# Attention in a decoder layer: separate PSUM banks for maxima, projections and scores, and another order of a step

### What does this kernel compute?

```python
q = einsum('bsd,hdk->bhsk', layernorm(x), Wq)
k = einsum('bsd,hdk->bhsk', ctx, Wk); v = einsum('bsd,hdk->bhsk', ctx, Wv)
attn = einsum('bhsk,bhtk->bhst', q, k) / sqrt(16)
attn = where(mask == 0, -inf, attn)
o = einsum('bhst,bhtk->bhsk', softmax(attn), v)
x = x + einsum('bsd,ed->bse', o as (b, s, 256), Wo)
```

### What was edited?

The PSUM banks of the attention are dealt out anew: three for scores (each half as much as before, so 12 score pieces and 12 exponentials a step in place of 6), one for the projections, two for the maxima alone. The two halves of the key projection stand apart in the order, as do the three value projections, and the query projection stands between the halves. The 16 maxima are spread over the whole step, the first at its start. Keys and queries are reloaded in two halves of pairs of heads, each with its own semaphore, when the matching half of the scores is done. ScalarE's context split and VectorE's late routing piece are placed elsewhere. The computation is the same.

```diff
         psum = ctx.enter_context(nc.psum_tensor("psum_c", [P, 8, 512], F32))
-        SCORE, O, KV, MISC = 0, 4, 5, 7
+        SCORE, KV, O, MAX, MISC = 0, 3, 4, 5, 7
...
-        STEPS = 2 * len(ROWS)
+        STEPS = NG * len(ROWS)
+        BANKS = 3
         NC = len(ROWS)
...
-        max_t = psum[0:NH, O, NG * L:NG * L + L]
+        max_t = psum[0:NH, MAX + 1, CP:CP + L]
...
                 if has(m, p, -2):
-                    sp.wait_ge(kq_in[p], 16 * TURNS * m)
+                    for half in range(2):
+                        sp.wait_ge(kq_in[half][p], 16 * TURNS * m)
...
-                if has(m, p, -2):
-                    sp.wait_ge(pe_score, STEPS * (n - 1))
                 sp.wait_ge(k_out, 32 * (n + 1))
-                for i in range(TERMS):
-                    sp.dma_start(keys[p][PL * i:PL * (i + 1)].bitcast(F32),
-                                 key_turn[p, KEY_TERM[i]].rearrange("(r i) c -> i r c", i=PL)).then_inc(kq_in[p], 16)
...
-                sp.wait_ge(q_out, 32 * (n + 1))
-                for i in range(TERMS):
-                    for j in range(2):
-                        rows = slice(PL * i + DK * j, PL * i + DK * (j + 1))
-                        sp.dma_start(queries[p][rows, :, j * L:(j + 1) * L].bitcast(F32),
-                                     query_turn[p, QUERY_TERM[i]].rearrange("(r j d) l -> j d r l", j=2, d=DK)[j]
-                                     ).then_inc(kq_in[p], 16)
+                for half in range(2):
+                    if has(m, p, -2):
+                        sp.wait_ge(pe_score, STEPS * (n - 2) + STEPS // 2 * (half + 1))
+                    pairs = slice(PAIRS // 2 * half, PAIRS // 2 * (half + 1))
+                    for i in range(TERMS):
+                        sp.dma_start(keys[p][PL * i:PL * (i + 1), pairs].bitcast(F32),
+                                     key_turn[p, KEY_TERM[i]].rearrange("(r i) c -> i r c", i=PL)[:, pairs]
+                                     ).then_inc(kq_in[half][p], 16)
+                    if half == 0:
+                        sp.wait_ge(q_out, 32 * (n + 1))
+                    for i in range(TERMS):
+                        for j in range(2):
+                            rows = slice(PL * i + DK * j, PL * i + DK * (j + 1))
+                            sp.dma_start(queries[p][rows, pairs, j * L:(j + 1) * L].bitcast(F32),
+                                         query_turn[p, QUERY_TERM[i]].rearrange("(r j d) l -> j d r l", j=2, d=DK)[j][:, pairs]
+                                         ).then_inc(kq_in[half][p], 16)
...
-                for k in range(KD):
+                for k in ks:
                     cols = slice(k * P, (k + 1) * P)
+                    if k:
+                        pe.wait_ge(v_klo, KD * n + k)
+                    elif n:
+                        pe.wait_ge(act_v, NC * max(n - 1, 1))
                     for d in range(KD):
-                        last = split_product(psum[:, KV + k, 0:CP], w_hi[:, 0, d, cols], w_lo[:, 0, d, cols],
+                        last = split_product(psum[:, KV, 0:CP], w_hi[:, 0, d, cols], w_lo[:, 0, d, cols],
                                              ctx_hi[p][:, d, :], ctx_lo[p][:, d, :], d == 0, d == KD - 1)
                     last.then_inc(pe_k, 1)
...
+                if c:
+                    pe.wait_ge(act_v, NC * n + c)
+                elif n == 0:
+                    pe.wait_ge(v_klo, KD)
+                elif has(m, p, 1):
+                    pe.wait_ge(v_klo, KD * (n + 2))
                 else:
-                    pe.wait_ge(act_v, NC * n + 1)
+                    pe.wait_ge(act_v, NC * n)
                 start, rows = ROWS[c]
                 for d in range(KD):
...
             def max_scores(m, p, heads):
                 n = at(m, p)
...
-                    if h == 0:
-                        pe.wait_ge(kq_in[p], 16 * TURNS * (m + 1))
-                    if h < 2 and n == 0:
-                        pe.wait_ge(v_klo, 2 * KD)
-                    elif h < 2:
-                        pe.wait_ge(act_v, NC * n + 2 + h)
-                    else:
+                    if h % HEADS == 0:
+                        pe.wait_ge(kq_in[h // HEADS][p], 16 * TURNS * (m + 1))
+                    if n and h == 1:
+                        pe.wait_ge(v_shift, n)
+                    elif n or h > 1:
                         pe.wait_ge(v_max, NH * n + h - 1)
                     r, j = h // 2, h % 2
-                    pe.matmul(psum[0:L, KV + (h + 1) % 2, 0:CP], queries[p][:, r, j * L:(j + 1) * L],
+                    pe.matmul(psum[0:L, MAX + h % 2, 0:CP], queries[p][:, r, j * L:(j + 1) * L],
                               keys[p][:, r, :], start=True, stop=True).then_inc(pe_max, 1)
...
                 n = at(m, p)
                 pe.wait_ge(v_max, NH * (n + 1))
-                if has(m, p, -1):
-                    pe.wait_ge(act_o, n)
                 pe.transpose(max_t, row_max[:], ident[0:L, 0:L]).then_inc(pe_maxt, 1)
...
-                    last.then_inc(pe_score, 1)
+                if STEPS * n + u >= BANKS:
+                    pe.wait_ge(act_exp, STEPS * n + u - BANKS + 1)
+                out = psum[0:rows, SCORE + u % BANKS, :]
+                cols = slice(start, start + rows)
+                for j in range(2):
+                    pe.matmul(out[:, QW * j:QW * (j + 1)], keys[p][:, 2 * g + j, cols],
+                              queries[p][:, 2 * g + j, :], start=j == 0, stop=False)
+                if u == 0:
+                    pe.wait_ge(v_shift, n + 1)
+                pe.matmul(score_pairs(out), shift_w[:, g, cols],
+                          shift[p][:].rearrange("k (j l) -> k j l", j=2), start=False, stop=True
+                          ).then_inc(pe_score, 1)
...
@@ -1099,53 +1099,70 @@
             def sequence(m, p):
                 nxt = after(m, p, 1) if has(m, p, 1) else None
+                aft = after(m, p, 2) if has(m, p, 2) else None
                 prv = after(m, p, -1) if has(m, p, -1) else None
-                aft = after(m, p, 2) if has(m, p, 2) else None
+                def head(h):
+                    if nxt:
+                        max_scores(*nxt, [h])
+                head(0)
                 if aft:
-                    project_k(*aft)
+                    project_k(*aft, [0])
+                head(1)
+                if aft:
                     norm_transposes(*aft)
                 scores(m, p, 0)
                 if aft:
                     project_q(*aft)
                 scores(m, p, 1)
+                head(2)
+                if aft:
+                    project_k(*aft, [1])
+                head(3)
+                scores(m, p, 2)
                 if nxt:
                     project_v(*nxt, 0)
-                    project_v(*nxt, 1)
+                head(4)
+                scores(m, p, 3)
                 if prv:
                     o_transposes(*prv, bool(aft))
+                head(5)
+                scores(m, p, 4)
+                if nxt:
+                    project_v(*nxt, 1)
+                head(6)
                 routing.tensor_piece(pe, at(m, p), psum[:, O, :])
-                def head(h):
-                    if nxt:
-                        max_scores(*nxt, [h])
-                scores(m, p, 2, [0])
+                if not nxt:
+                    routing.gate(pe, 6, psum[:, KV, :])
+                scores(m, p, 5)
+                head(7)
                 if nxt:
                     project_v(*nxt, 2)
-                else:
-                    routing.gate(pe, 6, psum[:, KV, :])
-                head(0)
-                scores(m, p, 2, [1])
-                for half in range(2):
-                    head(1 + half)
-                    scores(m, p, 3, [half])
-                head(3)
-                mix_values(m, p, 0)
-                head(4)
+                scores(m, p, 6)
+                head(8)
+                scores(m, p, 7)
                 if prv:
                     on_transposes(*prv)
-                for half in range(4):
-                    head(5 + half)
-                    scores(m, p, 4 + half // 2, [half % 2])
-                for g in range(1, NG):
-                    head(7 + 2 * g)
-                    mix_values(m, p, g)
-                    head(8 + 2 * g)
-                    if g == 1 and not nxt:
-                        routing.rank(pe, 6, psum[:, KV + 1, :])
-                head(15)
+                head(9)
+                scores(m, p, 8)
+                scores(m, p, 9)
+                head(10)
+                scores(m, p, 10)
+                head(11)
+                scores(m, p, 11)
+                head(12)
+                mix_values(m, p, 0)
+                head(13)
+                mix_values(m, p, 1)
+                if not nxt:
+                    routing.rank(pe, 6, psum[:, MAX, :])
+                head(14)
                 if prv:
                     project_out(*prv)
+                head(15)
...
```

(137 more changed lines are left out.)

### What does the profiler show before the change?

How to read it: one execution, slowest core, us unless ns; L and a number is a source line. 1 busy time by engine, 2 the same in 40 slices (tenths; PEclk the granted TensorE clock), 3 DMA queues, 4 the chain that set the end, 5 groups by cost and what they waited for, 6 DMA issues and landing times. The chain is left out here.

```text
span 1301.3 us, 28020 instructions
## 1 busy us (share of the span) xinstructions
PE 1161.9 (89%) x9931; PEld 944.5 (73%) x9931; DVE 839.4 (65%) x2750; ACT 585.2 (45%) x1202; POOL 406.2 (31%) x352
## 2 busy tenths in 40 slices
PE   4888988898976999999999999999999537999992
PEld 2565765566554888888888888888888426999992
DVE  5878777866845567767777776877767332444441
ACT  2555555554531544554554454455444212444440
POOL 1133333332342212211332322232331522344442
PEclk9999999999996999999999999999999858999997
DMA  4899980000007697787779778778866379444444
GB/s 127 181 202 194 199 162 1 1 1 1 1 1 166 146 224 190 193 203 176 187 201 234 190 194 229 161 198 222 215 178 156 94 264 355 75 76 81 76 65 121
DMA packets 171532, 193.19 MB, mean 148 GB/s; under 512 B 56569, under 2 KB 158918, under 8 KB 171334
## 3 DMA queue, kind: packets, MB, share of 16 engines
q1 hardware_dynamic: 150886, 169.78, 52.7%
q0 software_dynamic: 12304, 14.10, 6.7%
q10 hardware_dynamic: 8208, 7.53, 2.1%
HBM read 126.94 MB, written 94.37 MB: 170 GB/s over the span
## 5 line engine op out<-in xcount | busy, mean ns | idle before, releaser
L1359 DVE CUSTOM_DVE_ANT_0 scored<-psum_c,bias_row 100x362 f32<-100x362 f32 x512 | 263.2, 533 | 89.8 <-PE psum_c L1016 80.1
L1205 ACT ACTIVATE probs<-psum_c 121x800 f32<-121x800 f32 (+1 forms) x192 | 160.9, 838 | 75.1 <-PE psum_c L1041 75.1
L1016 PE MATMUL psum_c<-keys,queries 96*100 96x362 f32 x512 | 177.0, 375 | 8.7 <-DMA queries<-query_turn 7.2
L1037 PE MATMUL psum_c<-queries,keys 96*121 96x256 f32 (+1 forms) x768 | 160.4, 290 | 0.0
L294 PE MATMUL psum_m<-u_t,w_in 128*128 128x400 f32 x320 | 129.6, 538 | 23.5 <-DVE acc L529 23.4
L1041 PE MATMUL psum_c<-shift,shift_w 116*121 116x400 f32 (+1 forms) x384 | 133.3, 347 | 0.8 <-DVE shift L1368 0.8
L2028 POOL DMA_INDIRECT acc_scratch<-y,x x57 | 88.2, 1547 | 143.4 <-DMA acc_scratch<-y,x 112.1
L1037 PEld LDWEIGHTS psum_c<-queries,keys 96*121 96x121 f32 (+1 forms) x768 | 129.7, 183 | 1.7
L1016 PEld LDWEIGHTS psum_c<-keys,queries 96*100 96x100 f32 x512 | 82.9, 167 | 47.1 <-DVE row_max L1359 28.6
L1278 POOL TENSOR_TENSOR ctx_lo<-ctx_raw,ctx_hi 128x724 fp32r<-128x724 f32 x32 | 55.9, 1747 | 170.2 <-ACT ctx_hi L1169 170.2
L294 PEld LDWEIGHTS psum_m<-u_t,w_in 128*128 128x128 f32 x320 | 58.3, 198 | 60.7 <-DVE acc L529 27.3
(11 more groups left out here) (222 smaller groups left out, 2629.3 us busy)
## 6 DMA issues: line engine op xcount, KB each, us to landing
keys<-key_turn SPq DMA_DIRECT2D x96, 362.0 KB, 5.6
slot_scratch<-in_empty SPq DMA_DIRECT2D x3, 8643.0 KB, 95.6
w_f<-split_scratch SPq DMA_DIRECT2D x8, 2048.0 KB, 17.4
key_turn<-k_hi SPq DMA_DIRECT2D x32, 362.0 KB, 4.9
key_turn<-k_lo SPq DMA_DIRECT2D x32, 362.0 KB, 6.3
ctx_raw<-in_ctx_t SPq DMA_DIRECT2D x32, 361.0 KB, 6.2
queries<-query_turn SPq DMA_DIRECT2D x192, 50.0 KB, 6.0
ws_raw<-in_w SPq DMA_DIRECT2D x16, 512.0 KB, 7.2
```

The costliest lines, as they stand in the source:

```text
L1016: pe.matmul(psum[0:L, KV + (h + 1) % 2, 0:CP], queries[p][:, r, j * L:(j + 1) * L], keys[p][:, r, :], start=True, stop=True).then_inc(pe_m ...
L1037: pe.matmul(out[:, QW * j:QW * (j + 1)], keys[p][:, 2 * g + j, cols], queries[p][:, 2 * g + j, :], start=j == 0, stop=False)
L1205: act.activation(probs[pr][0:rows, c, :].rearrange("p (a b) -> p a b", b=2 * L), score_pairs(psum[0:rows, first:first + 2, :].rearrange("p ...
L1359: dve.tensor_tensor_reduce(out=scored[h % 2][:], in0=psum[0:L, KV + (h + 1) % 2, 0:CP], in1=bias_row[:], scale=1.0, scalar=-3e38, op0=ALU. ...
```

### How long did it take before?

| what | value |
|---|---|
| time, median of 3 | 1302.62 us (1300.61 to 1303.26) |
| profiled execution | 1303.46 us, its span 1301.3 us |
| busy over the span: TensorE, VectorE, ScalarE, GpSimd | 1161.9, 839.4, 585.2, 406.2 us |
| busy from 450 to 1010 us (560 us), in the same order | 557.96, 410.46, 280.08, 149.04 us |
| granted TensorE clock from 450 to 1010 us | 1.00 |
| DMA share from 450 to 1010 us | 0.76 |
| VectorE's placement of the maxima (once a step, 32 in all) | first at 422.2 us, last at 1011.9 us |

### What did the forecast say?

PE was taken to bound the attention's 32 steps, 19.0 us apart; with the reload landing at 21.0 us, a step was put at 20.5 us, 1.5 us more over 31 steps, 46 us slower: 1349 us, range 1285 to 1390 us.

### What happened to the run time?

Run time went up by 2.6%.

The changed kernel takes 1336.19 us (1332.04 to 1341.03), the kernel before 1302.68 us in the same comparison: a ratio of 1.0262, 95% interval 1.0218 to 1.0305, or 33.5 us more.

The account below looks back on a forecast made before the run.

Parts of the forecast that it names:

- TensorE would stand before the first maximum in each step: Attention step's start: the reload lands at 21.0 us, beyond 18.2 and 19.0, so a step takes 20.5 us.
- The first terms of the sum: Reload chain: low keys' store issues near 6.4 us, lands 6.3 us later at 12.7; nine loads issue by 16.3 us.
- The last term: End of the reload chain: the last half-size load lands some 4.7 us after the issues, at 21.0 us.
- Own banks and a spread over the whole step can take back most: Maxima in attention: most of 1.2 us a step lost to VectorE returns; a step could come to about 18.2 us.
- stays off the path: ScalarE in attention: twelve half-size exponentials cost it more than six, but it is half idle and does not delay the step.

### Why the time was forecast well and its reason was not

**The time and its side were right.** 1349 us was forecast, in a range of 1285 to 1390 us; 1336.19 us was measured. A step was put at 20.5 us and took 20.1. That the two are so near is in good part luck: the step that was to give the loss failed, and a cost that the forecast had put at nothing took its place.

**The step that failed: "TensorE would stand before the first maximum in each step".** The forecast had the reload (keys and queries stored to DRAM and loaded back in another layout) land 21.0 us after its step began, later than a step is long. In the trace of the changed kernel it had landed after 19.0 us by the median (16.7 to 21.8), and TensorE waited for it in 7 steps of 31, for 11.3 us, and not in each. The first terms of the sum were near: the low keys' store issued after 6.5 us (6.4 forecast), the reload began 5.6 us later by the median (6.3 forecast; 6.0 to 8.7 us in the steps with weight traffic, 3.9 to 5.8 us in the others), and the nine loads issued in 4.3 us (3.6). The last term was mis-sized: the last load landed 1.5 us after the issues ended, and not 4.7, a figure taken from loads of twice the size. With the first two maxima moved some 2.5 us later the wait for the reload fell to 0.6 us, and the kernel still took 1335.2 us.

**What was overlooked: the single projection bank, the largest cause of the loss that the runs isolate.** The change pays for the maxima's own banks by taking one of the two projection banks away. That bank is free only when ScalarE has copied the high part of a key half out of it and VectorE has taken the rest, the low part. The forecast has no term for this. In a version of the changed kernel with the maxima back in one block, giving the projections a second bank, with the key halves side by side again, lowered the time from 1336.0 to 1321.2 us: 14.8 of 33.2 us. In the order of the kernel before, where the two key halves stand side by side, the bank costs more: with three half-size score banks that kernel takes 1303.1 us, and with the projections then confined to one bank and the maxima in the other two, 1412.5 us, 109.4 us more. In the changed kernel itself, 33.5 us slower than before, TensorE waits 0.81 us in 30 of 31 steps for the low part of the keys before a value projection, 24.3 us in all. How much of the 33.5 us is the bank's was measured in no run: with that projection one score piece later this wait fell to 6.9 us, and the kernel took 1341.8 us, as others grew.

The Trainium skill, page "PSUM — Partial Sum Buffer", section "PSUM bank collisions raise a hardware error", asks that PSUM be guarded by semaphores by bank (in its simple version), not by address. The kernel does, and the trace shows what it costs here: 0.81 us in 30 of 31 steps behind one bank with two readers.

**A second step failed: "Own banks and a spread over the whole step can take back most" of the 1.2 us a step that TensorE lost to VectorE's maxima.** The wait before the transpose of the maxima did go, from 15.6 us to 4.5 us that the trace puts on issue. But the order did that, with two mixings of values between the last maximum and the transpose: with the same own banks and the maxima in one block it was 15.6 us again. The maxima themselves waited 27.4 us in place of 22.7, as they stand among VectorE's other work. Three cures moved the wait there: 36.9 us with the value projection later, 40.6 with the first maxima later, 46.7 with these two and the routing piece back, all between 1334.8 and 1341.8 us. In the old order with one projection bank, too, own banks left the maxima's wait where it was (22.6 us, 21.8 without).

**The clock was not in the forecast.** TensorE was granted 0.50 of its clock, 1.2 GHz, for 21.0 us of the 31 steps, 3.7 before the change; half of the 17.3 us more is 8.7 us of the 34.0. One of these falls came after TensorE had stood for 1.84 of 6 us, 0.54 behind the low part of the keys and 1.30 behind a maximum that came after the moved routing piece; with that piece put back, this fall and the two like it are gone. The page "TensorE: Matmul & The Clock Gate" of the Trainium skill, section "HAM oscillation — how this bites in real kernels", counts the cost of such stretches as half of their length. This accounting fits: with half taken off, the span less its waits comes to 509.8 us before and 514.3 us after, and without that to 511.6 and 524.8. With the clock drops nearly gone (8.2 us, or 3.1 with the maxima in one block) the time did not fall (1334.8 and 1336.0 us), since waits took their place, so the clock alone is not the cause.

**That ScalarE "stays off the path" with twelve half-size exponentials held in the old order of work:** with them alone the kernel before took 1302.8 us, and with three score banks as well 1303.1 us.

**What stays open.** 18.4 us of the loss remained with two projection banks and the maxima in one block. The trace puts it on the wait of the query projection for the norm copy (ScalarE's copy of the normalized queries; 13.2 us) and on that before the first maximum (10.3 us), where the kernel before has neither; a wait of 4.5 us before the second maximum is gone. Both belong to that version's order, with one half-size score piece and not two ahead of the query projection, and no run took them away. So how the changed kernel's own 33.5 us divide between the bank, the order that it forces, the spread of the maxima and the clock was not settled. The reload in halves was not run alone.

### What carries over to other kernels?

Before a PSUM bank is moved from one use to another, price the use that loses it: count the copies that must drain the bank, and what work stands between two writes of it. When TensorE and VectorE are coupled in order at many points, a wait removed at one of them can appear at the next, as it did here in three runs; giving the bank back did lower the time. A forecast by transfer times must size the transfers as they will be: at half the size the loads of queries landed in 2.6 us in place of 6.0, those of keys in 3.4 in place of 5.6.

### What had not been expected of the hardware

- A 25 KB load of queries landed in 2.6 us by the median, a 50 KB one in 6.0 us, in bursts of nine each; the 181 KB load of keys took 3.4 us against 5.6 us for 362 KB. The issue of each took about as long as before: nine in 4.3 us by the median, 4.4 before.
- Two waits of TensorE that sum to 1.84 us in 6 us were followed by 4 us at a granted clock of 0.57, though TensorE was busy for 3.85 us of these. The kernel before, where TensorE was idle for 2.0 us of the 560 from 450 to 1010 us, had a clock of 1.00 there.
- One bank less for the projections moved the time by 109.4 us in one and the same order of work, with the same 9931 matmuls on TensorE.
